# Gated products of the next batch placed in four expert tiles instead of ahead of them

**Profiler page.** How to read it: one execution, slowest core, us unless ns; L and a number is a source line. 1 busy time by engine, 2 the same in 40 slices (tenths; PEclk the granted TensorE clock), 3 DMA queues, 4 the chain that set the end, 5 groups by cost and what they waited for, 6 DMA issues and landing times.

```text
span 1486.1 us, 21919 instructions
## 1 busy us (share of the span) xinstructions
PE 1292.2 (87%) x7743; PEld 610.2 (41%) x7781; DVE 1041.8 (70%) x1916; ACT 797.0 (54%) x1296; POOL 400.9 (27%) x459
## 2 busy tenths in 40 slices
PE   2688788988999899998989889898999988999786
PEld 1114354324633266233643247232653346433541
DVE  6967789575985779667895769757896658824641
ACT  1054136772477534874467624775358734687365
POOL 4201423023331232214230232313322142302330
PEclk7568899998999999999999999999999989999899
DMA  3304382317514264225623265142733173202730
GB/s 115 95 9 128 121 220 90 109 46 209 165 42 128 85 201 138 86 58 173 191 76 116 63 183 179 29 127 90 215 120 96 49 209 131 91 3 89 236 100 14
DMA packets 120734, 171.75 MB, mean 116 GB/s; under 512 B 18153, under 2 KB 98354, under 8 KB 120626
## 3 DMA queue, kind: packets, MB, share of 16 engines
q0 software_dynamic: 27168, 90.44, 20.0%
q1 hardware_dynamic: 92514, 79.38, 18.1%
q10 hardware_dynamic: 944, 0.54, 0.1%
HBM read 116.88 MB, written 52.89 MB: 114 GB/s over the span
## 4 chain that ended last, share of the span: by engine, by line
PE 47%; DVE 29%; ACT 11%; issue 5%; DVEq 3%; DMA 3%; another core or an unknown queue 1%; POOL 1%; SPq 0%; ACTq 0%; POOLq 0%
DVE nm L943 19%; PE sums L1349 9%; PE mx L1357 9%; ACT ex L711 9%; PE ring L1234 7%; PE mx L1311 3%; PE ring L1434 3%; PE sums L1446 3%; PE ring L1240 3%; PE ring L1229 3%; DVE nm L947 3%; PE sums L1401 2%; PE ring L1290 2%; PE ring L1311 1%; DMA wx_sb<-wx,wx_row 1%
## 5 line engine op out<-in xcount | busy, mean ns | idle before, releaser
L711 ACT ACTIVATE ex<-mx 128x1024 f32<-128x1024 f32 x512 | 496.2, 1027 | 110.3 <-PE mx L1357 103.9
L943 DVE TENSOR_REDUCE nm<-mx 128x2 f32<-128x1024 f32 x422 | 490.6, 1217 | 85.7 <-PE mx L1311 68.4
L1357 PE MATMUL mx<-qs,ks 74*128 74x512 bf16 (+1 forms) x986 | 274.8, 386 | 38.3 <-ACT ex L711 20.7
L732 ACT ACTIVATE ex<-ring,wx_sb 128x128 f32<-128x128 f32 x480 | 136.8, 368 | 204.2 <-PE ring L1434 183.4
L1311 PE MATMUL mx<-ks,qs 64*128 64x512 bf16 x844 | 162.5, 405 | 53.1 <-DVE nm L943 48.3
L561 POOL DMA_INDIRECT wx_sb<-wx,wx_row x120 | 114.6, 955 | 258.2 <-PE sums L1446 243.6
L1357 PEld LDWEIGHTS mx<-qs,ks 128*128 128x128 bf16 (+1 forms) x1024 | 79.2, 98 | 248.9 <-ACT ex L711 160.4
L947 DVE TENSOR_REDUCE nm<-ring 128x1 f32<-128x512 f32 x180 | 115.3, 684 | 46.4 <-PE ring L1311 45.2
L1434 PE MATMUL ring<-xsT,wx_sb 128*128 128x128 f32 x960 | 136.6, 286 | 8.1 <-ACT xsT L665 4.7
L1349 PE MATMUL sums<-ex,vs 128*18 128x512 f32 x1024 | 137.7, 610 | 0.0
L1446 PE MATMUL sums<-wx_sb,ex 128*128 128x128 f32 x960 | 135.9, 285 | 0.0
(11 more groups left out here) (193 smaller groups left out, 1373.3 us busy)
## 6 DMA issues: line engine op xcount, KB each, us to landing
scratch<-parts SPq DMA_DIRECT2D x64, 384.0 KB
ks<-scratch SPq DMA_DIRECT2D x256, 64.0 KB, 2.2
qs<-scratch SPq DMA_DIRECT2D x256, 64.0 KB, 2.2
scratch<-parts SPq DMA_DIRECT2D x32, 256.0 KB
xs<-x_sorted POOLq DMA_DIRECT2D x24, 256.0 KB, 8.1
o_sorted<-xs POOLq DMA_DIRECT2D x24, 256.0 KB, 2.8
rest<-parts SPq DMA_DIRECT2D x32, 128.0 KB
x_sb<-x SPq DMA_DIRECT2D x8, 256.0 KB
```

The source lines that it names most:

```text
L711: act.activation(ex[:, ex_buffer(l, b, k), 2 * i:2 * i + 2, :], mx[bank][:, :, :], ACT.Exp, scale=SCALE).then_inc(mx_free[bank], 1)
L732: last = act.activation(ex[:, free_buffer(it, "tiles"), c, i % TG * P:i % TG * P + P], bank[:, c * P:(c + 1) * P], ACT.Silu, bias=wx_sb[n ...
L943: dve.tensor_reduce(nm[l][:, t, h:h + 2], mx[bank][:, :, :], AX.X, ALU.max, negate=True).then_inc(mx_free[bank], 1)
L1357: return pe.matmul(bank, ks[l][r, h, s * P:(s + 1) * P], qs[l][r, h, :], start=True, stop=True)
```

**Timings so far.**

| what | value |
|---|---|
| time, median of 3 runs | 1486.24 us (1476.87 to 1487.87) |
| profiled execution: own time, span | 1489.63 us, 1486.1 us |
| TensorE matmul busy | 1292.2 us (87%) |
| VectorE busy | 1041.8 us (70%) |
| ScalarE busy | 797.0 us (54%) |
| chain that ended last: PE, DVE, ACT | 47%, 29%, 11% |
| pairs of maxima on VectorE (L943) | 422, mean 1217 ns |

**Task.**

```python
xn = _layernorm(x)
x = x + attn0(xn) + ffn0(xn)          # 16 heads of width 8
xn = _layernorm(x)
x = x + attn1(xn) + moe1(xn)
# ffn0: gate, y = fp4_linear(xn, w_gate), fp4_linear(xn, w_up)      (128 -> 352)
#       h = silu(gate) * y ;  fp4_linear(h, w_down)                 (352 -> 128)
# attn: softmax(q k^T / sqrt(8)) v @ w_out
# moe1: out = silu(xf @ Ws1 + bs1) @ Ws2 + bs2, and for the top 2 of 8 experts
#       out += w * (silu(xf @ We1[e] + be1[e]) @ We2[e] + be2[e])
```

**Change tried.** The four `ffn_up` blocks, one per 128 tokens, leave the place ahead of the tiles and stand in tiles 2, 5, 8 and 11, right behind that tile's hidden product on TensorE and behind its Silu on ScalarE. On VectorE the multiplication stands behind the tile's first two pairs of maxima. Three of the four pairs of maxima that stood between the blocks go to tiles 0, 1 and 2, which hold 4, 3 and 3 pairs instead of 3, 2 and 2; one stays ahead. The order of the ring follows. The last turn has no next batch and stays as it was.

```diff
-PLACES = 10
-TILE_PAIRS = [3, 2, 2]
+PLACES = 7
+TILE_PAIRS = [4, 3, 3]
+FFN_TILES = [2, 5, 8, 11]
@@ ring_uses, turn
-        for t in [] if last else range(NT):
-            r += ffn_up(t)
         r += [("X", 0)]
         for i in range(NTILE):
...
             r += [("Ht", i)]
+            if i in FFN_TILES and not last:
+                r += ffn_up(FFN_TILES.index(i))
@@ ScalarE, turn
-                for t in [] if last else range(NT):
-                    gates(part, it, t)
...
                     tile_silu(part, it, i)
+                    if i in FFN_TILES and not last:
+                        gates(part, it, FFN_TILES.index(i))
@@ VectorE, turn
-                for t in [] if last else range(NT):
-                    ffn_up(part, it, t)
-                    place_maxima(6 + t)
+                place_maxima(6)
                 for i in range(NTILE):
-                    for l, pair in maxima_of_tile(it, i):
+                    for n, (l, pair) in enumerate(maxima_of_tile(it, i)):
+                        if n == 2 and i in FFN_TILES and not last:
+                            ffn_up(part, it, FFN_TILES.index(i))
                         maxima(l, part, it, pair)
                         if pair == NPAIR - 1:
                             split_maxima(l, 0, NH)
+                    if i in FFN_TILES and not last and len(maxima_of_tile(it, i)) <= 2:
+                        ffn_up(part, it, FFN_TILES.index(i))
@@ TensorE, turn
-                for t in [] if last_turn else range(NT):
-                    ffn_up(part, it, t)
-                    place_maxima(6 + t)
+                place_maxima(6)
                 sorted_tokens(part, it, 0)
                 for i in range(NTILE):
...
                     tile_hidden(part, it, i)
+                    if i in FFN_TILES and not last_turn:
+                        ffn_up(part, it, FFN_TILES.index(i))
                     pairs = maxima_of_tile(it, i)
                     for l, pair in pairs[:2]:
                         maxima(l, part, it, it if l else it + 1, pair)
```

**Predicted.** It took the tiles as bound by VectorE and TensorE almost equally (44.1 and 43.9 us busy). Terms -4.2 + 5.6 + 4.0 - 2.0 = +3.4 us per turn, seven times +24, shaded to 1508 us, range 1484 to 1527.

**Outcome.** The kernel now needs 3.3% more time.

| | before | after |
|---|---|---|
| time, median of 10 runs | 1487.69 us | 1532.58 us (1528.95 to 1548.03) |
| ratio | | 1.0334, 95% interval 1.0293 to 1.0375 |
| profiled execution: own time, span | 1489.63 us, 1486.1 us | 1556.06 us, 1553.6 us |
| TensorE, VectorE busy | 1292.2, 1041.8 us | 1314.3, 1040.3 us |
| VectorE idle ahead of pairs of maxima (L943) | 85.7 us | 142.1 us |

A forecast was written before the change was run, and what follows sets the result against it.

The forecast's parts named there:

- the direction: Whole kernel: slower by over 1%, chance 0.58; within 1% 0.26, faster by over 1% 0.16.
- Gained ahead of the tiles: Front block before the sorted tokens' transposes: about 6.5 us earlier, less 2.2 us waiting for tokens, 4.2 us gained per turn.
- Work added to the tiles: VectorE in the tiles: three more pairs 3.5 us plus four products 2.1 us, 5.6 us per turn.
- VectorE starved: Four tiles with products: next pair 2 us later, queued pairs covering half, 1 us lost each, 4 us per turn.
- The mechanism: Two-bank ring: up product waits for four Silus (1.14 us) to read the hidden product; in-order TensorE issues no scores meanwhile.
- Idle time that would absorb part of this: VectorE in the tiles: of its 4.4 us idle, 2 us absorb part of the loss, -2.0 us per turn.
- The sum: Per turn: -4.2 + 5.6 + 4.0 - 2.0 = +3.4 us, seven times +24 us.

**Why the prediction was wrong.**

The forecast was slower, 1508 us; the direction held and the size did not, 45 us instead of about 20. Main cause of the measured outcome: in each of four tiles a turn, TensorE forms the next batch's gate and up products ahead of the tile's pairs of scores, and the up product waits for a PSUM bank that ScalarE has yet to read (the products share two banks in turn); VectorE, which reduces the pairs, then stands idle about 1.9 us per tile. With the gate product moved ahead of the tile's hidden product, so that this wait is gone, the ratio to the kernel before fell from 1.0334 to 1.0130; with both products behind the pairs it fell to 1.0087.

Point by point, in us per turn:

- Gained ahead of the tiles: forecast 4.2, since I let the transposes of the sorted tokens wait 2.2 us for the tokens' read. Measured 6.6 (14.55 to 7.96) in a turn at full clock, with no such wait. The 2.2 us were read from one turn, in which the reads were issued 2.2 us behind the shared expert's first biases (695.66 against 693.43 us); in five other turns of the kernel before they were issued 0.7 to 3.3 us ahead of them, and in the turn measured after, 1.4 us ahead (1087.82 against 1089.25). In turn 0 the wait did come, and at 10.2 us it took the whole gain.
- Work added to the tiles: forecast 5.6 of VectorE, measured 6.3 (46.88 to 53.16). As a busy time this held. As a price it held only where the products did not move: with three pairs of maxima moved alone, the tiles grew by 2.6 us and the kernel by 14 us, but with the products alone moved the tiles were as long (64.3 us) as with both (63.9).
- VectorE starved: forecast 4.0, one microsecond in each of four tiles, because I took half of the delay as covered by queued pairs. The mechanism was right. Measured 2.01 + 1.82 + 1.82 + 1.93 = 7.6: the next pair came 3.50 us after the one ahead of it, and with 1.82 us idle only 3.50 - 1.82 = 1.7 us of that was covered by queued reductions.
- Idle time that would absorb part of this: forecast 2.0. This step failed. VectorE's idle time in the tiles did not shrink, it rose from 4.6 to 10.7, so the new idle time is 6.1 where the sum had 4.0 - 2.0 = 2.0; with the products alone moved it was 64.30 - 49.21 = 15.1. Of the idle time before, 3.3 us were themselves waits for TensorE's scores (10.3 after), so it was no room for more products on TensorE.

The sum was +3.4 a turn; it was +5.8 in six turns (12.4 - 6.6), and some 12 or more in turn 0. The step that failed is thus the net idle time of VectorE in the tiles, mis-sized by 4.1 us a turn.

Splitting the 12.4 us that the tiles grew by: 3.7 are the wait on the ring (63.9 to 60.2 us without it), a further 1.4 came back with both products behind the pairs (60.2 to 58.8 us; the intervals of these two ratios overlap, so the times alone do not separate them), and 7.3 stay with the best order tried. Up to 0.7 of the 1.4 us can be a second wait on the banks: TensorE's hidden product of the next tile waited 0.95 us for VectorE's multiplication in the changed kernel, 0.72 us with the gate moved ahead, and not at all with both products behind the pairs. Of the 7.3 us VectorE's own moved work is 53.59 - 46.88 = 6.7. These 7.3 stand against the 6.6 gained in front: ahead of the tiles TensorE ran the block without a gap, so the work was not hidden there, but no room for it was free in the tiles either. Even the best order came out 0.9% slower than the kernel before (1.0056 to 1.0119).

The Trainium skill, in the page Perfetto Trace Analysis (section Matmuls), says that independent matmul groups should rotate through different PSUM banks so that their evacuation overlaps the next group's matmuls. The trace agrees: with two banks and three products in a row, the third waited 0.64 us for ScalarE to read the first.

By the single runs TensorE's clock does not make the 45 us. Those with the same mean granted clock can be set side by side: at 0.944 to 0.949 the changed kernel took 1529 to 1533 us and the kernel before 1480 to 1487. For the best order it matters: with both products behind the pairs a run took 1494.2 us at 0.944 and 1484.1 us at 0.948, where the kernel before took 1486.7 and 1479.8, so at equal clock about 4 to 8 us are left of the 13.

What stays open: the changed kernel was not run beside the variants, so 1.0334 and the later ratios come from different times, between which the kernel before moved from 1487.69 to 1475.55 us, 0.8%. The 2.0 and 2.5 points that the two better orders gave back are more than that.

**What to carry to other kernels.**

Before work is moved into a loop that two engines share at 90%, write down the order of the one that feeds the other and ask how long the other goes without new input; that gap, less what is queued, is the new idle time (here 3.50 - 1.7 us), and the mean idle share does not show it. In a ring of two banks, the second of two products directly behind another product needs that one's bank and waits if its reader is not done, as in each of the four tiles here: put one product ahead of it, or put the block behind work that uses other banks. A dense block moved between two dense stages cost more than it gained here even in the best order tried.

**What the runs showed of the hardware.**

- Moving only the products left four pairs in front, and TensorE paused there for 0.74 to 1.51 us three times within 5 us. The granted clock then stood at 0.52 over the next 10 us, and the same eight matmuls took 2.05 instead of 1.13 us. Over the first 10 us of the tiles it was 0.51 to 0.61 in five of the six turns behind turn 0, and 0.85 in the other, which had the same three pauses; that the pauses bring the clock down is not shown.
- Taking out a wait of 0.64 us in TensorE's row brought the next pair 0.9 us earlier (2.60 against 3.50 us between pairs). Rows without a wait overlap (a pair from 753.33 us lasts 0.39 us and the next row starts at 753.65), so the gap in the row understates the delay by some of that; the three products also changed their order, and no run here separates the two.
